# Token lists by slot, rows gathered by the experts, and fused row stages in a four-layer graph network with mixtures of experts

**Profile.** The page is one execution under the profiler, slowest core; times in us unless marked ns, Lnnn a source line. Parts: engine busy times, 40 slices in busy tenths (PEclk is TensorE's granted clock), DMA queues, the critical chain, the costliest instruction groups (busy, mean ns, idle before and its releaser), DMA issues. The chain is left out here.

```text
span 7539.4 us, 99595 instructions
## 1 busy us (share of the span) xinstructions
PE 5461.1 (72%) x21529; PEld 4028.7 (53%) x21530; DVE 3677.6 (49%) x9820; ACT 1745.2 (23%) x4815; POOL 3334.6 (44%) x3325
## 2 busy tenths in 40 slices
PE   4895885958889988879996788454645666517766
PEld 2444673746667766656885566343423444304456
DVE  8885554535545545552002554503348888673211
ACT  2970001210000000012221000221345555512333
POOL 5887773037757757742002677023324444210011
PEclk8996556975665565569998555677767777758888
DMA  2002332533333333321554334054414444410045
GB/s 93 2 2 78 105 104 44 196 110 105 105 94 105 104 95 104 105 65 47 170 193 140 102 104 101 9 163 150 134 42 121 124 125 127 118 45 10 6 139 164
DMA packets 421507, 744.21 MB, mean 99 GB/s; under 512 B 93666, under 2 KB 279532, under 8 KB 420780
## 3 DMA queue, kind: packets, MB, share of 16 engines
q0 software_dynamic: 155584, 399.82, 19.2%
q1 hardware_dynamic: 265692, 341.79, 14.0%
q10 hardware_dynamic: 144, 1.64, 0.1%
HBM read 644.32 MB, written 98.27 MB: 98 GB/s over the span
## 5 line engine op out<-in xcount | busy, mean ns | idle before, releaser
L692 PE MATMUL a_pa<-a_oh,a_rows 128*128 128x128 f32 x8320 | 2287.3, 430 | 441.5 <-DMA a_rows<-table,a_ix 176.9
L646 POOL DMA_INDIRECT a_rows<-table,a_ix x2080 | 1974.8, 949 | 832.5 <-issue 568.3
L692 PEld LDWEIGHTS a_pa<-a_oh,a_rows 128*128 128x128 f32 x8320 | 1802.1, 303 | 926.7 <-issue 662.9
L679 DVE TENSOR_TENSOR t_sb<-t_sb,a_pa 128x256 f32 x2080 | 874.5, 420 | 1093.1 <-PE a_pa L692 996.3
L1892 POOL DMA_INDIRECT mx_at_rows<-heads,mx_at_ix x416 | 493.1, 1185 | 691.1 <-PE mx_at_pa L1938 578.1
L735 ACT COPY t_ast<-t_sb 128x256 f32 x125 | 45.4, 402 | 2754.1 <-PEq L85 2713.1
L1268 DVE TENSOR_TENSOR e_ys<-e_py,e_bl 128x256 f32<-128x256 f32 x188 | 79.9, 425 | 1112.4 <-PE e_py L1218 1112.4
L1289 POOL DMA_DIRECT2D ybuf<-e_ys x110 | 73.7, 670 | 1214.8 <-DVE e_ys L1268 1207.8
L1208 PE MATMUL e_phid<-e_xt,e_w 128*128 128x256 f32 (+1 forms) x2800 | 529.9, 347 | 45.8 <-DMA e_bl<-in_L_ffn_expert_b 26.9
L1208 PEld LDWEIGHTS e_phid<-e_xt,e_w 128*128 128x128 f32 x2800 | 460.5, 194 | 109.1 <-issue 59.2
L262 POOL DMA_INDIRECT rec<-es_recs,es_tgt x350 | 446.0, 1274 | 163.4 <-issue 163.4
(11 more groups left out here) (528 smaller groups left out, 6287.0 us busy)
## 6 DMA issues: line engine op xcount, KB each, us to landing
mx_work<-bc SPq DMA_DIRECT2D x160, 320.0 KB, 3.4
e_w<-in_L_ffn_W SPq DMA_DIRECT2D x33, 1024.0 KB
a_rows<-table,a_ix POOLq DMA_INDIRECT x2080, 2.7
e_wl<-in_L_ffn_W SPq DMA_DIRECT2D x32, 1024.0 KB
e_wl<-in_L_ffn_Wd SPq DMA_DIRECT2D x32, 1024.0 KB
e_xb<-xbuf SPq DMA_DIRECT2D x78, 256.0 KB, 2.7
ybuf<-e_ys POOLq DMA_DIRECT2D x78, 256.0 KB
e_w<-in_L_ffn_w SPq DMA_DIRECT2D x16, 1024.0 KB
```

Of the source, the lines that this page charges most:

```text
L646: g.indirect_dma_start(rows[:, j, :], None, table, bass.IndirectOffsetOnAxis(ap=ix[:, j:j + 1], axis=0)).then_inc(landed[j].sem, 16)
L679: v.tensor_tensor(acc[:, :, ts(tile, P)], acc[:, :, ts(tile, P)], pa[:, j % NB, 0:D].rearrange("p (k n) -> p k n", k=KD), ALU.add).then_in ...
L692: mm = pe.matmul(pa[:, j % NB, q * P:(q + 1) * P], rows[:, j, q * P:(q + 1) * P], oh[:, j, :], start=True, stop=True)
```

**Starting point.**

| what | value |
|---|---|
| time, median of 3 runs | 7545.16 us (7539.55 to 7546.96) |
| the profiled execution's own time, and its span | 7541.17 us, 7539.4 us |
| TensorE matmul busy | 5461.1 us, 72% |
| VectorE busy | 3677.6 us, 49% |
| GpSimd busy | 3334.6 us, 44% |
| ScalarE busy | 1745.2 us, 23% |
| mean granted TensorE clock | 0.722 |
| moved over DMA | 744.21 MB |
| aggregations' matmuls (line 692) | 2287.3 us, 8320 of them |
| experts' matmuls (lines 1208 and 1218) | 529.9 and 512.3 us |

**Reference program.**

```python
x = x + L0_gnn(layernorm(x), ...)      # weighted sum over 50000 edges, then a 256x256 product
x = x + L0_ffn(layernorm(x), ...)      # top-1 of 8 experts, capacity 489, 256 -> 1024 -> 256
x = x + L1_gnn(layernorm(x), ...)      # three rounds: product, sum over edges, bias, relu
x = x + L1_ffn(layernorm(x), ...)      # top-2 of 8 experts, and a shared expert
x = x + L2_gnn(layernorm(x), ...)      # sum over edges, product, batch norm, relu
x = x + L2_ffn(layernorm(x), ...)      # top-2 of 6 experts with three 256x256 layers
x = x + L3_gnn(layernorm(x), ...)      # graph attention beside a Mamba scan, gate, feed-forward
x = x + L3_ffn(layernorm(x), ...)      # common 256 -> 1024, top-1 of 8 output matrices
```

```python
probs = softmax(x @ gate_w + gate_b)
idx = argmax(probs); pos = (cumsum(one_hot) * one_hot).sum(-1) - 1
buf[idx, pos] = x
h = relu(buf @ w1 + b1); ybuf = h @ w2 + b2
y = ybuf[idx, pos] * prob
```

**Patch.**

1. The transform, the normalisation after it and, behind the first and the third kind of product, the logits become one phase, `refresh`, in groups of five tiles: the product of group g, the statistics of group g, and the turning of group g-2 alternate. The combine and the normalisation that follows it become the same phase, with the rows of the expert output gathered through a ring of 16. There are five such phases.
2. Routing no longer scatters rows. The normalisation stores its rows to a DRAM table in their own order, and routing makes a list of token numbers by slot: each token's slot is split into a lane and a tile, both are written as half-size one-hots, eight columns at a time, and TensorE multiplies them (25 or 50 accumulated products).
3. The expert phase gathers the rows of each block from the table by an indirect DMA on GpSimd. The first hidden layer waits for its own weights alone; the later ones, or the output layer, wait for the others.
4. The clearing of the DRAM buffer in the edge sort is gone.

```diff
-                for r in range(0, xbuf.shape[0], P * ZERO_ROWS):
-                    n = min(P * ZERO_ROWS, xbuf.shape[0] - r) // P
-                    sp.dma_start(xbuf[r:r + n * P, :].rearrange("(p t) d -> p (t d)", p=P), zeros[:, 0:n * D]).then_inc(cleared, 16)
-                sp.wait_ge(cleared, 16 * -(-xbuf.shape[0] // (P * ZERO_ROWS)))
...
-                c(v.tensor_copy(tgt_u[:, :], pos[:, :]))
-                v.sem_inc(ready, 1)
+                c(v.tensor_scalar(slot_i[:, :], pos[:, :], -1.0, None, ALU.add))
+                c(v.tensor_scalar(part[:, :], slot_i[:, :], P - 1, None, ALU.bitwise_and))
+                c(v.tensor_copy(lane16[:, :], part[:, :]))
+                c(v.tensor_scalar(part[:, :], slot_i[:, :], 7, None, ALU.arith_shift_right))
+                c(v.tensor_copy(tile[:, :], part[:, :]))
+                c(v.tensor_scalar(first[:, :], k.iota[:, 0:NT], float(P), None, ALU.mult))
+                c(v.tensor_copy(iota16[:, :], k.iota[:, 0:P]))
+                c(v.tensor_tensor(same[:, :, :], k.iota[:, 0:SB].unsqueeze(1).broadcast_to([P, N, SB]), spread(tile[:, :], SB), ALU.is_equal))
+                for q in range(C):
+                    s = slice(q * NT, (q + 1) * NT)
+                    c(v.tensor_tensor(tiles[:, s, 0, :], same[:, s, :], spread(first[:, :], SB), ALU.mult))
+                c(v.tensor_scalar(tiles[:, :, 1, :], same[:, :, :], k.pnum[:, 0:1], None, ALU.mult))
+                for n in range(0, N, HOT):
+                    m = min(n + HOT, N)
+                    v.tensor_tensor(lanes[:, n:m, :], iota16[:, :].unsqueeze(1).broadcast_to([P, m - n, P]), spread(lane16[:, n:m], P),
+                                    ALU.is_equal).then_inc(hot, 1)
                 if share is not None:
                     sh.add(v)
+                v.wait_ge(drawn, 1)
+                c(v.tensor_copy(total[:, :], pp[:, 0, 0:SB]))
+                c(v.tensor_tensor(k.source[:, 0:SB], total[:, :], pp[:, 0, SB:2 * SB], ALU.add))
...
+                def invert():
+                    for n in range(N):
+                        if n % HOT == 0:
+                            pe.wait_ge(hot, n // HOT + 1)
+                        mm = pe.matmul(pp[:, 0, 0:2 * SB], lanes[:, n, :], tiles[:, n, :, :].rearrange("p a s -> p (a s)"), start=n == 0, stop=n == N - 1)
+                    mm.then_inc(drawn, 1)
+
+                if share is None:
+                    invert()
+                else:
                     for c in range(NG):
                         if c + 1 < NG:
                             sh.hide(pe, c + 1)
                         sh.give(pe, c)
+                        if c == 1:
+                            invert()
 
             if share is not None:
                 @b.sync
                 def _(sp):
                     sh.load(sp)
 
-            @b.gpsimd
-            def _(g):
-                g.wait_ge(ready, 1)
-                for t in range(NT):
-                    for q in range(C):
-                        g.indirect_dma_start(xbuf, bass.IndirectOffsetOnAxis(ap=tgt_u[:, q * NT + t:q * NT + t + 1], axis=0),
-                                             k.y[:, t, :], None).then_inc(placed.sem, 16)
-                placed.wait(g, 16 * N)
...
+    own = hidden[0][0].shape[0] > 1
+    n_ld = 2 + 2 * (len(per) - own)
...
-                        sp.dma_start(xb[:, s, :, :], xbuf[ds(B * size, size), :].rearrange("(n p) d -> p n d", p=P)).then_inc(xloaded[s], 16)
                         for q, (w, bias, _) in enumerate(hidden):
                             if w.shape[0] > 1:
-                                sp.dma_start(ws[q][:, s, :, :], w[ds(e, 1), :, :].rearrange("a (k p) f -> p (a k) f", p=P)).then_inc(loaded[s], 16)
-                                sp.dma_start(bs[q][:, s, :], bias[ds(e, 1), :, :].rearrange("a p f -> p (a f)")).then_inc(loaded[s], 16)
+                                arrived = first if q == 0 else loaded
+                                sp.dma_start(ws[q][:, s, :, :], w[ds(e, 1), :, :].rearrange("a (k p) f -> p (a k) f", p=P)).then_inc(arrived[s], 16)
...
+                    if own:
+                        pe.wait_ge(first[s], 32 * i + 32)
                     pe.wait_ge(xt_copied[s], i + 1)
                     for l, (kt, ft) in enumerate(dims):
+                        if l == 1:
+                            pe.wait_ge(loaded[s], 16 * n_ld * i + 16 * n_ld)
                         sl = s if hidden[l][0].shape[0] > 1 else 0
                         for f in range(ft):
 
@@ -1210,6 +1230,8 @@
                             mm.then_inc(hmul, 1)
                     if more:
...
+                    if len(dims) == 1:
+                        pe.wait_ge(loaded[s], 16 * n_ld * i + 16 * n_ld)
...
+                def fetch(B):
+                    if B >= 2:
+                        g.wait_ge(xt_done[B % 2], B // 2)
                         g.sem_inc(passed, 1)
-                        g.dma_start(ybuf[ds(B * size, size), :].rearrange("(n p) d -> p n d", p=P), ys[:, s, :, :]).then_inc(stored[s].sem, 16)
-                for s in stored:
-                    s.wait(g, 16 * iters)
+                    for n in range(NR):
+                        col = B * NR + n
+                        g.indirect_dma_start(xb[:, B % 2, n, :], None, table,
+                                             bass.IndirectOffsetOnAxis(ap=k.source[:, col:col + 1], axis=0)).then_inc(xloaded[B % 2].sem, 16)
+
+                for B in range(3):
+                    fetch(B)
+                for B in range(nblocks):
+                    if B + 3 < nblocks:
+                        fetch(B + 3)
+                    g.wait_ge(ydone, B * NR + NR + 2)
+                    g.sem_inc(passed, 1)
+                    g.dma_start(ybuf[B * size:(B + 1) * size, :].rearrange("(n p) d -> p n d", p=P), ys[:, B % 2, :, :]).then_inc(stored[B % 2].sem, 16)
+                for q in stored:
+                    q.wait(g, 16 * iters)
...
+    def multiply(self, pe, t):
+        if t == 0:
+            pe.wait_ge(self.ld, self.loads)
+        if t >= self.BUFS:
+            pe.wait_ge(self.freed, t - self.BUFS + 1)
+        for q in range(KD):
+            mm = pe.matmul(self.pz[:, t % self.BUFS, 0:D], self.acc[:, q, ts(t, P)], self.wsb[:, q, :], start=q == 0, stop=q == KD - 1)
+        mm.then_inc(self.mul, 1)
+    def update(self, v, tiles):
+        x, k = self.k.x, self.k
+        if self.bias is None:
+            for t in tiles:
+                v.wait_ge(self.mul, t + 1)
+                v.tensor_tensor(x[:, t, :], x[:, t, :], self.pz[:, t % self.BUFS, 0:D], ALU.add).then_inc(self.added, 1)
+            return
...
+    RING = 16
...
+    def fetch(self, g):
+        back = self.k.back
+        for t in range(NT):
+            if t >= self.RING:
+                g.wait_ge(self.added, t - self.RING + 1)
+                g.sem_inc(self.passed, 1)
+            for q in range(self.choices):
+                g.indirect_dma_start(self.rows[:, t % self.RING, q, :], None, self.ybuf,
+                                     bass.IndirectOffsetOnAxis(ap=back[:, q * NT + t:q * NT + t + 1], axis=0)).then_inc(self.landed[t % self.RING].sem, 16)
...
+def refresh(nc, name, k, source, scale=None, table=None, keep=False, dest=None, gate=None, spill=None, eps=1e-5):
+    TB, SLOTS = 3, 2 * G
+    with Phase(nc, name) as ph:
...
+        wide = isinstance(source, Transformed)
+        sizes = [G] * NG if wide else [G] * (NG - 1) + [G - 2, 2]
+        groups = [range(sum(sizes[:g]), sum(sizes[:g + 1])) for g in range(len(sizes))]
+        last, behind = len(groups), 2 if wide else 0
+        def scaled_row(t):
+            return k.y[:, t, :] if keep else stage[:, t % SLOTS, :]
...
+                    if table is not None:
+                        for t in range(NT):
+                            sp.wait_ge(scaled, t + 1)
+                            sp.dma_start(table[ts(t, P), 0:D], scaled_row(t)).then_inc(stored[t % SLOTS], 16)
+                    if spill is not None:
+                        sp.wait_ge(source.added, NT)
+                        sp.dma_start(spill, k.x).then_inc(spilled, 16)
+                        sp.wait_ge(spilled, 16)
+                    if table is not None:
+                        for n, s in enumerate(stored):
+                            sp.wait_ge(s, 16 * len(range(n, NT, SLOTS)))
...
+                def scale_rows(g):
+                    tiles = groups[g]
+                    s = slice(tiles[0], tiles[-1] + 1)
+                    v.wait_ge(root, g + 1)
+                    c(v.reciprocal(rstd[:, s], rstd[:, s]))
+                    if scale is not None:
+                        c(v.tensor_tensor(rstd[:, s], rstd[:, s], scale[:, s], ALU.mult))
+                    for t in tiles:
+                        if not keep and t >= SLOTS:
+                            if dest is not None:
+                                v.wait_ge(tdone, t - SLOTS + 1)
+                            if table is not None:
```

(132 more changed lines are left out.)

146 lines of the change are left out of this document (113 added, 33 removed).

**Forecast.** No single engine was taken to bound the kernel, but a chain of phases closed by barriers. Routing 96, row stages 95 and experts 40, less 5, sum to 226 us saved, giving 7320 us, range 7250 to 7410.

**Effect.** Faster: a run takes 3.0% less time than it did.

The changed kernel takes 7319.25 us (median of 8 runs, 7313.41 to 7323.87) against 7543.54 us before (8 runs, 7539.55 to 7551.97): 224.3 us less, a ratio of 0.9701 with a 95% interval from 0.9690 to 0.9711. The span of the profiled run is 7314.7 us.

The account below looks back on a forecast made before the run.

Parts of the forecast that it names:

- Routing: Routing phases: row scatters of 1.27 us each give way to lists built on VectorE; gain put at 96 us.
- The second mixture: Routing beside the shared expert, where scatters cost nothing: the change was to lose about 8 us there.
- The price of a lane comparison: List building on VectorE: a 128x1024 comparison was priced at 1.22 us, four for 25 columns, seven for 50.
- Product, normalisation and logits in one phase: Two fused row stages: each was to take about 60 us instead of 84.5, saving 24 us, twice.
- The pace of about 9 us a group: Fused product stages: TensorE or VectorE was to pace each group of five tiles at about 9 us.
- Combine and normalisation in one phase: Normalisation, 28 us, folded into the combine's gathers: tail of about 10 us, twice, about 17 us with the spill; 36 + 11 saved.
- Experts: Expert phases: splitting the weight wait was to gain 40 us, at four starts and in the third layer's waits.
- each of four phase starts: Start of each expert phase: splitting the weight wait was to give some 5 us.
- The third phase: Third expert layer: splitting the weight wait was to remove most of its 26.9 us of waits.
- Stores of rows in two normalisations: Two more normalisations store their rows to DRAM, which was to give back about 6 us.
- the clearing of the buffer: Edge sort: the clearing was held to be hidden behind the record scatter and worth 1 us.
- The forecast way to slower: Row gathers queued on GpSimd arrive late, 4 us in each of 110 blocks: 440 us, about 7760 us; chance of slower 0.03.

**Why the prediction was right.**

Predicted were 7320 us and a range from 7250 to 7410; measured were 7319.25. The mechanism is the one predicted, but that the two numbers agree to 1 us is luck: the terms of the sum, put at 226 us, came to 235.0, and a phase that was not in the sum took 11.6 us back.

The main cause of the outcome is that this kernel is a chain of phases closed by barriers, and that three kinds of dead time inside them went. The routing phases waited for GpSimd to issue 25 or 50 row scatters; with token lists in their place the four routing phases give 95.6 us net. The row stages ran as separate phases, each with its own fill and drain; the five fused ones give 97.8 us. The expert phases give 42.6 us, 32.2 of them in the third. With the fused stages alone the kernel took 7463.34 us and with lists and experts alone 7407.74, beside 7546.06 for the kernel before; their gains of 82.7 and 138.3 us add up to 221.0, the whole gave 224.3. The fused stages gave 96.6 us in their own phases there, and the attention and scan phase, whose code they leave alone, took 19.3 us of it back.

Routing. It was argued that a scatter costs 1.27 us of the end of its phase and that building the lists costs VectorE 9 us for 25 columns and 18 for 50. The three plain routings were put at -28, -28 and -48 us and gave -29.2, -30.4 and -54.3. The second mixture was put at +8 us, without saying what for, and gave +18.3. That term was mis-sized: the shared expert has two output buffers, and TensorE stood 14.5 us with both full until VectorE had built the lists and added the biases. With the biases and the first five adds put ahead of the lists the phase took 189.8 us instead of 206.6, and the kernel 7296.02 us. The two misses cancel: 113.9 - 18.3 = 95.6 us, where 104 - 8 = 96 was forecast.

From the slots to the finished list it took 9.4 us for 25 columns and 18.6 for 50, close to the 9 and 18 forecast, but not for the reasons given: seven lane comparisons at 1.22 us and ten short steps of about 0.2 us would be some 10.5 us. The rest is three kinds of wide instruction for the tile part, which were not named and took 3.28, 3.48 and 1.00 us in the third mixture.

The price of a lane comparison, 1.22 us, was taken from comparisons in float32 and held for these in bf16. The Trainium skill, in "VectorE: DVE Perf Modes", section "Mode 2×_1P", asks for a 16-bit type and a step of one for two results a cycle. The lane comparisons are bf16, but one operand repeats each value, and they took 1.22 us for 128x1024, the same as the attention's in float32. The trace agrees.

Product, normalisation and logits in one phase. Put at 60 us each, 24 saved; measured 60.4 and 73.4 us, 23.0 and 18.1 saved. Some 7 of the 18.1 us may be the clock and not the fusion: before, the second layer's logits ran for 31.8 us at a granted clock of 0.61, and in the kernel with the lists and the gathering experts alone the same code took 24.8 us at 0.90. The prediction named the lag of two groups only as a cost, a tail. It is the condition of the whole gain: with the turning right behind the product the two stages took 89.8 and 102.0 us, longer than the separate phases, and the kernel 7373.97 us. The pace of about 9 us a group that the sum used exists only with it; without it a group took 17.2 us, 4.5 of the 8.6 us more as a wait of TensorE for VectorE and 4 as the same products at a granted clock of 0.70 over the group instead of 0.97.

Combine and normalisation in one phase. Put at -18, -18 and, where x is also spilled, -11 us; measured -16.8, -21.4 and -18.5. The spill cost less of the gain than feared.

Experts. Put at 40 us and measured at 42.6, but the parts are not those predicted. 5 us were expected at each of four phase starts, 20 together. That step failed. Counted from the barrier, the first output came 1.4, 0.5, 0.7 and 4.5 us sooner, 7.1 us together. In the first two mixtures TensorE can turn the first gathered rows 8.7 us after the barrier, where it could after 8.0 and 3.7, and the first 32 products of the first one, which the split wait lets start 2.3 us sooner, take 9.85 us (8.88 before), partly at the lower level of the clock, where those of the next block take 7.07.

The ends of the phases moved as well, which was not forecast. GpSimd's drain before the closing barrier took 3.98, 1.04, 0.63 and 5.29 us in the four phases, where before it took 1.37, 2.67, 2.51 and 2.67. So the first phase lost 1.1 us although its first output came sooner, and 1.6 of the second's gain of 1.8 us are its shorter drain. The traces do not show what the drain waits for.

The third phase was put at most of its 26.9 us of waits for weights and a start, and gave 32.2. With one wait for all weights it was back at 228.6 us and the kernel at 7354.06 us. So the split wait alone is worth 34.8 us of the kernel's time; in the four expert phases it is 39.6 of their 42.6 us, 31.2 of them in the third. The fourth phase gave 9.7 us.

Stores of rows in two normalisations were put at 6 us and cost 2.8; the clearing of the buffer was put at 1 us and gave 1.8.

Not in the sum at all was the attention and scan phase, 11.6 us longer with unchanged code. It took back the 9 us by which the terms of the sum came out above the forecast, 95.6 + 97.8 + 42.6 + 1.8 - 2.8 = 235.0 against 226. Its length was 1213.6 to 1232.9 us in one traced execution of each of seven kernels, and the longer ones tend to have more busy time in its 2326 matrix products, 753.7 us in the shortest and 767.3 in the longest. That this comes from how the granted clock falls on the phase's products is argued, not shown: the mean clock differs only between 0.72 and 0.73, and no run moved the phase in time and nothing else.

The forecast way to slower, that gathers issued by GpSimd come late in 110 blocks, did not happen: the second expert phase, with 32 blocks of two gathers each, took 475.1 us against 477.0, since each block's rows are asked for as soon as their buffer is free, a block ahead of use, and TensorE waited for gathered rows once, at the start.

**What to carry to other kernels.**

In a program of phases with barriers, add up what each phase loses at its own end, phase by phase; the busy shares of the whole did not move by more than three points here, and the time fell by 3%. When stages are fused, what fills one engine while another works on the same group is the lag between them: check the period of one group in the trace, since fusion without it was slower than separate phases. Before new work is put on an engine, look for who waits for that engine's next instruction: with two buffers, 15.5 us of comparisons and bias adds on VectorE (3383.68 to 3399.21 in its timeline) kept TensorE waiting for 14.5 us, and moving the biases and five adds ahead of the comparisons took 16.8 us off the phase.

**What the runs showed of the hardware that was not expected.**

A phase of the same instructions took between 1213.6 and 1232.9 us in seven kernels that differ elsewhere, and TensorE's busy time in it was between 753.7 and 767.3 us, while VectorE's stayed within 1 us. A logits phase of the same code took 31.8 us at a granted clock of 0.61 and 24.8 us at 0.90. Comparing two kernels to better than 0.3% by their total therefore needs a look at the phases that were not changed.

GpSimd's drain at the end of an expert phase took the same time in every kernel whose experts gather their rows, 3.98, 1.04, 0.63 and 5.29 us in the four phases, and 1.37, 2.67, 2.51 and 2.67 us in the two traced kernels without the gathers. It is up to 5.29 us in which the other engines wait at the barrier.

Behind a wait of 4.5 us, in a fused stage without the lag, TensorE's ten transposes took 2.40 us and its twenty logit products 4.28, at a granted clock of 0.50; in the changed kernel's stream without gaps, at 0.97, they took 1.62 and 2.30 us. A long wait is not needed for the lower level: later in that stream, behind a gap of 0.77 us, they took 2.29 and 4.27 us at 0.51. The Trainium skill, "TensorE: Matmul & The Clock Gate", Part 1, names two rates of this clock, 1.2 and 2.4 GHz, says that activity releases the higher one, and that its watch "doesn't reset when your kernel starts". With the first half of that the traces agree at the start of an expert phase: its first 32 products took 9.85 us against 7.07 us in the next block. The second half would let the same code meet the clock differently after a different past, as the scan phase may have done; no run here shows it by itself.

On VectorE 3200 elements took 1.05 us as a bf16 multiplication by one value per partition and 3.49 us as a comparison of two float32 operands.
